# Graph attention as a pipeline over batches, and diffusion on two batches side by side, in an eight-layer network kernel

### What does this kernel compute?

```python
def _L2_gnn_ref(h, adj_matrix, W, a):          # graph attention, h = layernorm(x)
    Wh = jnp.einsum('bnf,fo->bno', h, W)
    s1 = Wh @ a1                               # a1, a2: the halves of a
    s2 = Wh @ a2
    e = s1[:, :, None] + s2[:, None, :]
    e = jnp.where(e >= 0, e, ALPHA * e)        # ALPHA = 0.2
    e = jnp.where(adj_matrix[None] == 0, -jnp.inf, e)
    attention = jax.nn.softmax(e, axis=-1)
    return jnp.einsum('bij,bjo->bio', attention, Wh)

def _L3_gnn_ref(x, adj_mx, alpha_train, w, d, fc_in_w, fc_in_b, vt):   # diffusion, x = layernorm(x)
    x0 = x
    h = jnp.einsum('bnd,ed->bne', x, fc_in_w) + fc_in_b
    alph = jax.nn.sigmoid(alpha_train)[:, None]
    w_eff = w * jnp.clip(d, 0.0, 1.0) @ w.T
    for _ in range(8):                         # dt = 1/8
        ax = jnp.einsum('nm,bmd->bnd', adj_mx, h)
        h = h + dt * (alph * 0.5 * (ax - h) + h @ w_eff - h + x0)
    return h
```

### What was edited?

```diff
def graph_attention(nc, C, G, W):
     with ExitStack() as ctx:
         sb, sem = C.scope(ctx, "l2g")
         P8 = C.psum
...
+        ln = RowNorms(C, G, sb, sem)
+        w, wT, a = sb("w", [128, D + 1]), sb("wT", [128, D]), sb("a", [128, 2])
+        wa = sb("wa", [128, 1])
         mask = sb("mask", [128, 4, N])
...
+        xn = [sb(f"xn{i}", [128, TOK]) for i in range(2)]
+        xt = [sb(f"xt{i}", [128, TOK]) for i in range(2)]
+        wh = [sb(f"wh{i}", [128, TQ, D + 1]) for i in range(3)]
+        e = [sb(f"e{i}", [128, TQ, N]) for i in range(2)]
+        att = [sb(f"att{i}", [128, TQ, N]) for i in range(2)]
         attT = sb("attT", [128, 4, N])
...
+        nm, rs = ([sb(f"{n}{i}", [128, TQ]) for i in range(3)] for n in ("nm", "rs"))
+        loaded, folded, wa_ready = sem("loaded"), sem("folded"), sem("wa_ready")
+        xn_ready, xt_turned, xt_ready, lin_ready, wh_copied, e_ready, att_ready, turned, turn_copied, y_ready, added = (
+            sem(n) for n in ("xn_ready", "xt_turned", "xt_ready", "lin_ready", "wh_copied", "e_ready", "att_ready",
+                             "turned", "turn_copied", "y_ready", "added"))
         block = C.block(ctx)
+        def cols(i, w=128):
+            return slice(i * w, (i + 1) * w)
+        def pair(m, half):
+            return m[:, 2 * half:2 * half + 2, :].rearrange("p q d -> p (q d)")
         @block.sync
         def _(sp):
...
+            for dst, src in ((w[:, 0:D], W["W"]), (wT[:, :], W["WT"]),
+                             (mask[:, :, :], W["adj"].rearrange("(b p) n -> p b n", p=128)), (a[:, :], W["a"])):
                 sp.dma_start(dst, src).then_inc(loaded, 16)
...
         @block.tensor
         def _(pe):
             pe.wait_ge(loaded, 64)
             pe.matmul(P8[:, 0, 0:2], wT[:, :], a[:, :], start=True, stop=True).then_inc(folded, 1)
             pe.wait_ge(wa_ready, 1)
...
+            for i in range(-3, B):
+                if i >= 0:
+                    pe.wait_ge(att_ready, i + 1)
                     for j in range(4):
...
+                        if j == 3:
+                            pe.wait_ge(turn_copied, 4 * i + 1)
+                        for q in range(TQ):
+                            last = pe.transpose(P8[:, 3 + j % 3, cols(q)], att[i % 2][:, q, cols(j)], C.ident[:, :])
+                        last.then_inc(turned, 1)
+                if 0 <= i + 2 < B:
+                    k = i + 2
+                    pe.wait_ge(xt_ready, k + 1)
+                    if k:
+                        pe.wait_ge(wh_copied, k)
+                        pe.wait_ge(e_ready, k)
+                    for q in range(TQ):
+                        pe.matmul(P8[:, q // 2, cols(q % 2, D + 1)], xt[k % 2][:, cols(q)], w[:, :], start=True, stop=True)
+                    pe.matmul(P8[:, 2, :], wa[:, 0:1].broadcast_to([128, 128]), xt[k % 2][:, :],
+                              start=True, stop=True).then_inc(lin_ready, 1)
+                if 0 <= i + 3 < B:
+                    k = i + 3
+                    pe.wait_ge(xn_ready, k + 1)
+                    if k:
+                        pe.wait_ge(xt_ready, k)
+                    for q in range(TQ):
+                        last = pe.transpose(P8[:, 6, cols(q)], xn[k % 2][:, cols(q)], C.ident[:, :])
+                    last.then_inc(xt_turned, 1)
+                if i >= 0:
+                    pe.wait_ge(turn_copied, 4 * i + 4)
+                    if i:
+                        pe.wait_ge(added, i)
+                    for q in range(TQ):
+                        for j in range(4):
+                            last = pe.matmul(P8[:, 7, cols(q)], attT[:, j, cols(q)], wh[i % 3][:, j, 0:D],
+                                             start=(j == 0), stop=(j == 3))
+                    last.then_inc(y_ready, 1)
         @block.scalar
         def _(act):
...
+            ln.squares(act, xn)
+            act.wait_ge(ln.norms_ready, 1)
+            ln.rows(act, 0, xn[0]).then_inc(xn_ready, 1)
+            for i in range(-3, B):
+                if i >= 0:
+                    for j in range(4):
+                        act.wait_ge(turned, 4 * i + j + 1)
+                        if i and j == 0:
+                            act.wait_ge(y_ready, i)
+                        act.copy(attT[:, j, :], P8[:, 3 + j % 3, :]).then_inc(turn_copied, 1)
+                if 0 <= i + 2 < B:
+                    k = i + 2
+                    act.wait_ge(lin_ready, k + 1)
+                    for half in range(2):
+                        act.copy(pair(wh[k % 3], half), P8[:, half, 0:2 * D + 2])
+                    act.drain().then_inc(wh_copied, 1)
+                if 0 <= i + 1 < B:
+                    k = i + 1
+                    act.wait_ge(e_ready, k + 1)
+                    for q in range(TQ):
+                        act.activation(att[k % 2][:, q, :], e[k % 2][:, q, :], ACT.Exp, bias=nm[k % 3][:, q:q + 1],
+                                       accum_out=rs[k % 3][:, q:q + 1])
+                    act.drain().then_inc(att_ready, 1)
+                if 0 <= i + 3 < B:
+                    k = i + 3
+                    act.wait_ge(xt_turned, k + 1)
+                    act.copy(xt[k % 2][:, :], P8[:, 6, :]).then_inc(xt_ready, 1)
+                if 0 <= i + 4 < B:
+                    k = i + 4
+                    ln.rows(act, k, xn[k % 2]).then_inc(xn_ready, 1)
         @block.vector
         def _(v):
...
+            ln.means(v)
             v.wait_ge(folded, 1)
...
+            v.tensor_copy(w[:, D:D + 1], P8[:, 0, 0:1])
+            v.tensor_copy(wa[:, :], P8[:, 0, 1:2])
+            v.drain().then_inc(wa_ready, 1)
+            v.wait_ge(loaded, 64)
             v.tensor_scalar(mask[:, :, :], mask[:, :, :], 0.0, -1e30, ALU.is_equal, ALU.mult)
             v.drain()
...
+            ln.norms(v)
+            for i in range(-3, B):
+                if 0 <= i + 2 < B:
+                    k = i + 2
+                    ek = e[k % 2]
+                    v.wait_ge(wh_copied, k + 1)
+                    if k >= 2:
+                        v.wait_ge(att_ready, k - 1)
+                    for q in range(TQ):
+                        v.scalar_tensor_tensor(ek[:, q, :], mask[:, q, :], wh[k % 3][:, q, D:D + 1], P8[:, 2, :],
+                                               ALU.add, ALU.add)
+                    v.drain()
+                    v.scalar_tensor_tensor(flat(ek[:, :, :]), flat(ek[:, :, :]), 0.2, flat(ek[:, :, :]), ALU.mult, ALU.max)
+                    v.drain()
+                    v.tensor_reduce(nm[k % 3][:, :], ek[:, :, :], AX.X, ALU.max)
+                    v.drain()
+                    v.tensor_scalar(nm[k % 3][:, :], nm[k % 3][:, :], -1.0, None, ALU.mult)
+                    v.drain().then_inc(e_ready, 1)
+                if i >= 0:
+                    v.wait_ge(y_ready, i + 1)
+                    v.reciprocal(rs[i % 3][:, :], rs[i % 3][:, :])
+                    v.drain()
+                    for q in range(TQ):
+                        x = G.X[:, i * TQ + q, :]
+                        v.scalar_tensor_tensor(x, P8[:, 7, cols(q)], rs[i % 3][:, q:q + 1], x, ALU.mult, ALU.add)
+                    v.drain().then_inc(added, 1)
 def routed_experts(nc, C, G, W):
...
 def diffusion(nc, C, G, W):
...
     STEPS = 8
     DT = 1.0 / STEPS
     with ExitStack() as ctx:
         sb, sem = C.scope(ctx, "l3g")
         P8 = C.psum
...
+        ln = RowNorms(C, G, sb, sem)
         M = sb("M", [128, 4, N])
         alpha, car = sb("alpha", [1, N]), sb("alpha_row", [128, N])
         eye = sb("eye", [128, 4, 128])
         wT, wd, w2 = sb("wT", [128, D]), sb("wd", [128, D]), sb("w2", [128, D])
         dcl, fcT, fcb = sb("d", [128, 1]), sb("fcT", [128, D]), sb("fcb", [128, 1])
...
+        xn, xt, x0, hT, h = ([sb(f"{n}{i}", [128, TOK]) for i in range(2)] for n in ("xn", "xt", "x0", "hT", "h"))
         loaded, alpha_ready, alpha_active, wd_ready, w2_ready, ready = (
             sem(n) for n in ("loaded", "alpha_ready", "alpha_active", "wd_ready", "w2_ready", "ready"))
...
+        xn_ready, xt_turned, xt_ready, h0_ready, x0_ready, state_ready, turned, h_copied, stepped, added = (
+            [sem(f"{n}{i}") for i in range(2)] for n in
+            ("xn_ready", "xt_turned", "xt_ready", "h0_ready", "x0_ready", "state_ready", "turned", "h_copied", "stepped",
+             "added"))
+        SN = STEPS + 1
+        HALF = B // 2
         block = C.block(ctx)
...
+        def cols(i, w=128):
+            return slice(i * w, (i + 1) * w)
         @block.sync
         def _(sp):
...
             pe.wait_ge(loaded, 16 * 6)
             pe.matmul(P8[:, 0, :], C.ones[0:1, :], alpha[:, :], start=True, stop=True).then_inc(alpha_ready, 1)
             pe.wait_ge(wd_ready, 1)
...
+            pe.matmul(P8[:, 4, 0:D], wd[:, :], wT[:, :], start=True, stop=True).then_inc(w2_ready, 1)
             pe.wait_ge(ready, 1)
...
+            def inputs(i, s):
+                pe.wait_ge(xn_ready[s], i + 1)
```

(152 more changed lines are left out.)

### What did one profiled run look like?

One profiled execution on the slowest core, in us unless ns is written; L12 is line 12 of the kernel. 1 busy time (PEld: TensorE's weight loads), 2 busy tenths in 40 slices (PEclk: granted clock), 3 DMA queues, 4 the chain that ended last, 5 costly groups with the idle time before them and its releaser, 6 DMA issues. The chain is left out here.

```text
span 12772.8 us, 137965 instructions
## 1 busy us (share of the span) xinstructions
PE 7571.0 (59%) x28050; PEld 5080.5 (40%) x28056; DVE 7779.6 (61%) x33515; ACT 3423.6 (27%) x11308; POOL 514.6 (4%) x757
## 2 busy tenths in 40 slices
PE   6776777766655795910444444201357854787779
PEld 5666666666555563300222222101235433333332
DVE  6666666665666888886888888778643544322211
ACT  2222222232222554600333333100002323410033
POOL 0000000000000342300000000000000000000000
PEclk5555555555555897955555555555677876899978
DMA  0000000000000000000000000000000000000000
GB/s 20 1 1 0 1 0 0 1 1 1 1 1 1 15 1 1 0 0 15 1 1 1 1 1 1 1 0 0 0 14 3 1 4 0 4 4 0 0 3 13
DMA packets 38271, 35.49 MB, mean 3 GB/s; under 512 B 10138, under 2 KB 29928, under 8 KB 37355
## 3 DMA queue, kind: packets, MB, share of 16 engines
q1 hardware_dynamic: 37616, 29.02, 0.8%
HBM read 20.53 MB, written 8.48 MB: 2 GB/s over the span
## 5 line engine op out<-in xcount | busy, mean ns | idle before, releaser
L754 PE MATMUL banks<-st_sgn,st_add 128*128 128x384 bf16 x768 | 367.4, 478 | 1087.8 <-ACT st_sgn L792 1087.8
L268 PE MATMUL banks<-tri_pair_p,ones 128*128 128x1 f32 x1022 | 299.5, 362 | 1199.3 <-DVEq L434 1146.9
L792 ACT ACTIVATE st_sgn<-st_ring 128x384 bf16<-128x384 f32 x768 | 401.3, 523 | 1468.7 <-DVEq L948 1468.7
L415 DVE CUSTOM_DVE_ANT_0 tri_work<-banks,tri_row 128x512 f32<-128x512 f32 (+3 forms) x1279 | 654.3, 553 | 217.2 <-PE banks L211 141.6
L268 PEld LDWEIGHTS banks<-tri_pair_p,ones 128*128 128x128 f32 x1022 | 256.0, 311 | 1281.1 <-DVEq L434 1198.8
L241 PE MATMUL banks<-ident,tri_cur_hot 128*128 128x128 f32 x2558 | 722.5, 449 | 0.0
L2168 PE MATMUL banks<-ident,ZR 128*128 128x128 f32 x96 | 21.6, 418 | 1148.7 <-PEq L1195 671.9
L910 DVE SCALAR_TENSOR_TENSOR st_w<-st_x,st_d,st_ring 128x192 f32<-128x192 f32 (+1 forms) x1278 | 534.7, 418 | 179.8 <-issue 121.0
L754 PEld LDWEIGHTS banks<-st_sgn,st_add 128*128 128x128 bf16 x768 | 80.3, 105 | 1367.0 <-issue 1367.0
L241 PEld LDWEIGHTS banks<-ident,tri_cur_hot 128*128 128x128 f32 x2558 | 606.1, 333 | 0.0
L262 PEld LDWEIGHTS banks<-tri_ZU,tri_cur_hot 128*128 128x128 f32 x2398 | 568.9, 333 | 0.0
(11 more groups left out here) (1023 smaller groups left out, 19817.6 us busy)
## 6 DMA issues: line engine op xcount, KB each, us to landing
x<-X SPq DMA_DIRECT2D x1, 4096.0 KB, 15.9
out<-X SPq DMA_DIRECT2D x1, 4096.0 KB, 15.9
tri_adj_rows<-in_adj SPq DMA_DIRECT2D x1, 1024.0 KB, 5.5
tri_adj_cols<-in_adjT SPq DMA_DIRECT2D x1, 1024.0 KB, 7.7
U<-in_adjT SPq DMA_DIRECT2D x1, 1024.0 KB
UT<-in_l0g_WihT SPq DMA_DIRECT2D x1, 1024.0 KB
ZTP<-in_l0g_WhhT SPq DMA_DIRECT2D x1, 1024.0 KB
l2g_mask<-in_adj SPq DMA_DIRECT2D x1, 1024.0 KB, 5.1
```

The source lines that it names most:

```text
L268: pe.matmul(P_sum, C.ones[:, :], pair_p[:, :], start=True, stop=True).then_inc(p_summed, 1)
L415: v.tensor_tensor_reduce(work[:, b, c:N], PA[:, b, c:N], row[:, c:N], 1.0, 0.0, ALU.mult, ALU.add, q4[:, b:b + 1])
L754: pe.matmul(sums(c), add[:, EACH, :], flat(sgn[:, c % 8, :, :]), start=True, stop=False, skip_group_check=True)
L792: act.activation(sgn[:, c % 8, :, :], ring[:, r:r + 2, :], ACT.Sign).then_inc(signed, 1)
```

### What were the times without the change?

| what | value |
|---|---|
| median of 3 runs (range) | 12770.2 us (12768.63 to 12771.18) |
| the profiled execution: its own time, its span | 12774.61 us, 12772.8 us |
| graph attention, first turn of rows (L2615) / next layer's first squares on ScalarE (L2781) | 10401.47 us / 10898.8 us |
| diffusion, first turn of a state (L3537) / last one (L3546) | 11325.77 us / 12234.0 us |
| window 10410 to 10900: TensorE, VectorE, ScalarE busy of 490 us; granted clock | 217.78, 239.60, 151.89 us; 0.61 |
| window 11325 to 12236: TensorE, VectorE, ScalarE busy of 911 us; granted clock | 723.78, 187.24, 86.76 us; 0.94 |
| graph attention, per batch: 16 turns of att (L3195), 32 matmul passes for y (L3201) | 3.68 us, 3.84 us |
| ScalarE copy of 128x512 from a bank (L3223, L3560); Exp of 128x512 (L3217) with its accumulator read | 0.58 us; 0.70 + 0.19 us |
| VectorE on 128x512 with one operand in a bank (L3602) | 0.69 us |

### Did it help?

The edit saved 3.8% of the run time.

The changed kernel takes 12286.6 us (median of 4 runs, 12280.33 to 12290.79) where the kernel before takes 12770.69 (4 runs beside them, 12768.63 to 12779.62): ratio 0.962, 95% interval 0.9607 to 0.9632, 484 us less. The profiled executions have spans of 12282.8 and 12772.8 us, 490 apart.

A forecast was written before the change was run, and what follows sets the result against it. Both stages were taken as bound by a chain in which engines take turns; graph attention 487 to about 230 us (257 saved) and diffusion 909 to about 715 (194 saved), together 450, gave 12320 us, range 12270 to 12380.

The forecast's parts named there:

- the chain: Graph attention: e of a batch must be done before the next projection, through one bank; 12.6 us a batch, or 10.7.
- the clock, in both stages: Graph attention taken at 12 us a batch; diffusion's eight pairs at 680 us, or 710 if the clock falls at every end.
- Diffusion: Diffusion: one stream multiplies while the other waits; 4.8 us a step per batch, 77 + 4 + 4 for a pair, 194 saved.
- The later start: Squares of all tiles, 26 us, come first: graph attention starts some 20 us later, diffusion 21.
- y at the low clock: Graph attention: last 3.8 us in TensorE's own work per batch, 3.7 + 3.9 + 1.1 + 3.8, at the low clock.
- that case: Low clock throughout graph attention and with falls in diffusion: 12350 us for the kernel.
- The way to slower: Denser diffusion is granted only half the clock, its passes take twice as long: 12935 us; slower given 0.02.

### Why was the prediction right, and where its sizes were off?

**Main cause.** Work of different batches now overlaps. The forecast was 12320 us (12270 to 12380), 450 less; it came out at 12286.6, 484 less. With the two diffusion streams put one after the other the kernel took 12461.07 us, 174.5 more; with graph attention one batch at a time 12470.11, 183.5 more. So overlap carries about 358 of the 484 us, the two added up; both were not taken back in one kernel. The rest lies almost wholly in the same two stages: by the traces 83 us in graph attention and 40 in diffusion are left when nothing overlaps, although all squares are taken before the first batch. How these divide between the missing mask pass, the norm outside the loop, the earlier start of a batch's turn and the straight-line code was not tried apart.

**Graph attention, the chain: right.** The prediction said that the one bank with s2, which VectorE reads while it forms e, would still tie a batch to the next, at 12.6 us a batch at the low clock and 10.7 at the full one. The trace shows 12.39 near the start and 10.61 later. (The terms that the prediction lists add up to 12.4 and 10.5; 0.2 us stand in no term.) The 10.61 are 7.88 us from the first sum to the projection, 2.02 to the copy and 0.71 to the next sum, where 7.6, 2 and 0.9 were forecast. With two banks for s2 the batch took 9.47 us on average instead of 11.04, and VectorE was busy 140 of 171 us: the bank was the limit, as said, at a price of 1.6 us a batch. The Trainium skill, "PSUM — Partial Sum Buffer", section "PSUM bank collisions raise a hardware error", asks for PSUM to be guarded with semaphores by bank and quadrant, where "by bank is the simple version". The kernel's wait is by bank; no run here shows a collision.

**The term that was mis-sized: the clock, in both stages.** The prediction took 12 us a batch, nearer the low clock, and for diffusion 694 us, between 680 at the full clock and 710 if it fell at the end of every pair. Graph attention ran most of the time at the full clock (granted 0.90; the average interval was 11.04), diffusion all the time (1.00; 679 us from its first state on). That is 16 x 0.96 = 15 and 694 - 679 = 15 us too many. By the two traces, 490 us apart where 450 were forecast, these are most of the 40 that came on top; 10 more are the last layer, untouched, 516.9 us in the one trace and 527.2 in the other. The waits of 2.27 us at the end of a pair did not bring the clock down in this trace. In the old graph attention TensorE came back from its longest wait of a batch at 1.2 GHz, and the 16 turns took 3.68 us, which take 1.99 at 2.4 GHz:

```profile
10666.33 3.68 PE L3195 MATMUL banks<-ident,l2g_att 128*128 128x128 f32 x16 [13.31 <-ACTq L3218]
```

The Trainium skill, "TensorE: Matmul & The Clock Gate", section "What's actually happening", says that "the default state is throttled, and activity releases the throttle"; the trace agrees, with 0.61 granted before and 0.90 in the pipeline.

**The clock is not the cause.** With one batch at a time and eleven filler matmuls in TensorE's long wait the granted clock was 0.89, and a batch took 23.0 us; without the fillers 0.67 and 23.95; in the pipeline 0.90 and 11.04. The batches with fillers in which all of TensorE's work ran at the full clock took 21.30, so at most 2.7 of the 12.9 us between 23.95 and 11.04 are the clock. In a chain most of which is VectorE's and ScalarE's, a faster TensorE takes off little. In diffusion the steps of 5.84 and 4.81 us, with one stream after the other and with two side by side, both ran at the full clock: the eight passes over M took 3.68 us in each.

**Diffusion: right.** The prediction said 4.8 us a step, as TensorE's queue needs, and 77 + 4 + 4 = 85 for a pair. The trace shows 4.81 and 85.28. One stream after the other gave steps of 5.84 and 53.35 us a batch instead of 42.6.

**The later start: right.** 20 and 21 us were forecast for squaring all tiles first; the first batches start 22 and 20 us later.

**One step was wrong without consequence.** The prediction counted 3.8 us for y at the low clock. That is its time at the full one (3.74 in the pipeline); near the end of the stage, after a wait of 4.32 us, it took 6.03:

```profile
10607.41 6.03 PE L3223 MATMUL banks<-l2g_wh,l2g_attT 128*128 128x128 f32 x32 [4.32 <-DVEq L3295]
```

TensorE's own work at the low clock is then, by estimate, 3.7 + 3.9 + 1.1 + 6.0 = 14.7 us, more than the chain of 12.6. Had the clock stayed low, TensorE would have set the period, and the forecast for that case, 12350 us, would have been some 16 x 2.1 = 34 us short.

**The way to slower** (half the clock in diffusion, 12935 us) did not come: 1.00 was granted while TensorE was busy 650 of 679 us.

### What carries over to other kernels?

Where a stage is a chain over engines none of which is busy half the time, count the period that is left when batches overlap: each engine's own sum, and each buffer that one batch must give back before the next may use it; the longest of these is the new period. Here the one so forecast, through the shared bank, was right within 0.3 us at either clock. Price such a period at both levels of TensorE's clock: the pipeline brought its own clock up here, from 0.61 granted to 0.90, and most batches from the fourth on took the 10.61 us of the full clock. Once streams fill each other's waits, what remains is their common start and end, and a bank that is held too long.

### What did the runs show of the hardware that was not expected?

Filler matmuls did not hold the clock in every batch. With graph attention one batch at a time and eleven fillers in TensorE's long wait, these are the turns of att and y of two batches in a row:

```profile
10476.76 1.99 PE L3207 MATMUL banks<-ident,l2g_att 128*128 128x128 f32 x16 [2.08 <-ACTq L3236]
...
10479.56 3.84 PE L3214 MATMUL banks<-l2g_wh,l2g_attT 128*128 128x128 f32 x32 [0.81 <-ACT l2g_attT L3241]
...
10498.05 2.96 PE L3207 MATMUL banks<-ident,l2g_att 128*128 128x128 f32 x16 [2.08 <-ACTq L3236]
...
10501.68 5.73 PE L3214 MATMUL banks<-l2g_wh,l2g_attT 128*128 128x128 f32 x32 [0.68 <-ACT l2g_attT L3241]
```

After the same wait of 2.08 us the turns took 1.99 us in one batch and 2.96 in the next, and y 3.84 and 5.73. And a layer that the change does not touch, the last, was 10.3 us shorter in the trace of the changed kernel, and in the traces of all six kernels took between 516.9 and 527.2 us: a difference of some 10 us in a total of 12,300 needs no cause in the changed lines.
